# Layer 0's second score pass: the mask copied into the score banks by ScalarE instead of added by TensorE

**Profiler page.** One profiled execution on the slowest core, in us unless ns is written; L12 is line 12 of the kernel. 1 busy time (PEld: TensorE's weight loads), 2 busy tenths in 40 slices (PEclk: granted clock), 3 DMA queues, 4 the chain that ended last, 5 costly groups with the idle time before them and its releaser, 6 DMA issues.

```text
span 990.4 us, 13959 instructions
## 1 busy us (share of the span) xinstructions
PE 742.4 (75%) x4615; PEld 495.8 (50%) x4615; DVE 543.3 (55%) x1329; ACT 317.9 (32%) x655; POOL 346.5 (35%) x541
## 2 busy tenths in 40 slices
PE   1578999899887399998167777887786308999960
PEld 1344565556443156665124444454445308999960
DVE  1447767777763433333256767767764614555522
ACT  0204533444334122221023334433361103555520
POOL 7705446536633600001762554453301160000015
PEclk9769999999998599999558888988996557999995
DMA  7572676548691222221162443233600024364415
GB/s 244 138 204 76 191 222 207 155 154 253 189 369 47 69 75 86 89 92 58 50 166 70 104 119 84 72 101 83 173 13 1 11 81 152 128 196 139 155 38 159
DMA packets 106168, 124.22 MB, mean 125 GB/s; under 512 B 10692, under 2 KB 92108, under 8 KB 106050
## 3 DMA queue, kind: packets, MB, share of 16 engines
q1 hardware_dynamic: 95362, 106.15, 35.7%
q0 software_dynamic: 4608, 12.45, 4.2%
q10 hardware_dynamic: 6128, 4.73, 1.6%
HBM read 73.95 MB, written 49.41 MB: 125 GB/s over the span
## 4 chain that ended last, share of the span: by engine, by line
PE 61%; DVE 12%; issue 8%; POOL 7%; DMA 6%; ACT 3%; SPq 1%; ACTq 1%; POOLq 0%; DVEq 0%
PE ps L1180 7%; PE ps L1261 7%; PE ps L1247 6%; PE ps L963 5%; PE ps L1007 5%; DVE mx L1304 5%; PE ps L946 4%; PE ps L990 4%; PE ps L1195 3%; PE ps L1015 3%; PE ps L993 3%; PE ps L966 2%; PE ps L937 2%; PE ps L916 2%; ACT prob L763 2%
## 5 line engine op out<-in xcount | busy, mean ns | idle before, releaser
L763 ACT ACTIVATE prob<-ps 128x512 f32<-128x512 f32 x256 | 138.1, 596 | 264.5 <-PE ps L993 151.8
L1304 DVE TENSOR_REDUCE mx<-ps 128x2 f32<-128x512 f32 x256 | 166.1, 685 | 63.1 <-PE ps L966 40.4
L963 PE MATMUL ps<-qk 97*128 97x256 bf16 x512 | 104.3, 288 | 32.5 <-DVE mx L1304 20.2
L1007 PE MATMUL ps<-prob,v 128*32 128x256 f32 x1024 | 88.3, 423 | 24.7 <-DVE oT L1332 16.0
L990 PE MATMUL ps<-qk 100*128 100x256 bf16 x512 | 94.5, 278 | 4.8 <-issue 3.0
L963 PEld LDWEIGHTS ps<-qk 97*128 97x128 bf16 x512 | 38.4, 99 | 100.0 <-DVE mx L1304 69.4
L575 POOL DMA_INDIRECT xn_all<-y_tiles,y_slot x32 | 31.0, 969 | 132.3 <-DMA y_tiles<-prob 123.5
L1180 PE MATMUL ps<-w_place,prob 128*128 x156 | 75.4, 606 | 1.5 <-ACT prob L850 1.5
L1261 PE MATMUL ps<-w,hT_high 128*128 128x256 f32 (+1 forms) x384 | 69.9, 283 | 0.0
L706 POOL DMA_INDIRECT ctxT<-slots_out,slot x16 | 16.0, 1002 | 153.1 <-DMA slots_out<-eo 148.5
L990 PEld LDWEIGHTS ps<-qk 100*128 100x128 bf16 x512 | 47.4, 100 | 38.4 <-issue 18.8
(11 more groups left out here) (199 smaller groups left out, 1367.5 us busy)
## 6 DMA issues: line engine op xcount, KB each, us to landing
x_lists<-gate SPq DMA_DIRECT2D x16, 1024.0 KB, 9.3
w_raw<-in_w SPq DMA_DIRECT2D x16, 1024.0 KB, 6.0
k_parts<-ks SPq DMA_DIRECT2D x16, 384.0 KB, 2.7
q_parts<-qs SPq DMA_DIRECT2D x16, 384.0 KB, 2.8
qk<-q_parts SPq DMA_DIRECT2D x32, 192.0 KB
qk<-k_parts SPq DMA_DIRECT2D x32, 192.0 KB
prob<-x_lists SPq DMA_DIRECT2D x39, 128.0 KB, 2.0
y_tiles<-prob SPq DMA_DIRECT2D x39, 128.0 KB, 1.7
```

What stands on the lines that cost most here:

```text
L763: ins = act.activation(prob[:, u % 4, 2 * half:2 * half + 2, :], ps[2 * (u % 2) + half][:, :].rearrange("p (h s) -> p h s", h=2), ACT.Exp, ...
L963: ins = pe.matmul(bank[:, j * S:(j + 1) * S], qk[0:ROW_MASK + 1, b.p, 0, h, c * P:(c + 1) * P], qk[0:ROW_MASK + 1, b.p, 1, h, :], start=(j ...
L1007: ins = pe.matmul(pv_bank[32 * j:32 * j + 32, 0:S], v[:, b.p, c, g * HG + j, :], prob[:, u % 4, j, :], start=(c == 0), stop=(c == QC - 1), ...
L1304: dve.tensor_reduce(mx[:, c, 2 * pair:2 * pair + 2], mps[k % 2][:, :].rearrange("p (h s) -> p h s", h=2), AX_X, ALU.max).then_inc(s["mx_do ...
```

**Timings so far.**

| | before |
| --- | --- |
| time, median of 3 runs (lowest to highest) | 991.61 us (991.02 to 992.47) |
| the profiled execution's own time | 992.1 us |
| its span in the profile | 990.4 us |
| TensorE busy with products | 742.4 us (75%) |
| VectorE busy | 543.3 us (55%) |
| ScalarE busy | 317.9 us (32%) |
| GpSimd busy | 346.5 us (35%) |
| layer 0's second score pass | 67.97 to 309.7 us of the span |

**Reference program.**

```python
def _L0_xattn_ref(queries, keys, values, mask, Wq, bq, Wk, bk, Wv, bv, Wo, bo):
    ...
    energy = jnp.einsum('nqhd,nkhd->nhqk', q, k)
    energy = jnp.where(mask == 0, jnp.float32(-1e+20), energy)
    attn = jax.nn.softmax(energy / jnp.sqrt(jnp.float32(E)), axis=3)
    out = jnp.einsum('nhqk,nkhd->nqhd', attn, v).reshape(B, Q, E)
    return out @ Wo.T + bo
...
x = x + _L0_xattn_ref(_layernorm(x, axis=-1), ctx_1024, ctx_1024, mask_Bx1xSxS2_ik1, ...)
x = x + _L0_ffn_ref(_layernorm(x, axis=-1), ...)
x = x + _L1_xattn_ref(_layernorm(x, axis=-1), ctx_1024, mask_BxS2_bf1, ...)
x = x + _L1_ffn_ref(_layernorm(x, axis=-1), ...)
```

**Patch.** In layer 0 the identity product at the end of each pair of score products is gone. ScalarE instead copies the mask tile, repeated for the two heads, into a bank (`seed`) once the exponential has read it, and the score products accumulate on it (`start=False`). The copies for unit u + 2 follow the exponentials of unit u in ScalarE's order; those of units 6 and 7 seed units 0 and 1 of the next batch. The scores of a bank wait for its own copy. A new semaphore tells of the first half's exponential, and at the start four identity products with `start=True` write the four banks once. Layer 1 computes as before.

```diff
@@ exp
                 for half in range(2):
                     ins = act.activation(prob[:, u % 4, 2 * half:2 * half + 2, :],
                                          ps[2 * (u % 2) + half][:, :].rearrange("p (h s) -> p h s", h=2), ACT.Exp, scale=SCALE[layer])
-                ins.then_inc(s["exp_done"], 1)
+                    ins.then_inc(s[("exp_first", "exp_done")[half]], 1)
+
+            def seed(b, u):
+
+                if u == 0:
+                    act.wait_ge(s["mask_k_ready"], b.n + 1)
+                for half in range(2):
+                    if b.n * UNITS + u >= 2:
+                        act.wait_ge(*((s["exp_done"], b.n * UNITS + u - 1 + ST_CREDIT) if half else (s["exp_first"], b.n * UNITS + u - 1)))
+                    act.activation(ps[2 * (u % 2) + half][:, :].rearrange("p (h s) -> p h s", h=2),
+                                   mask_k[:, b.p, u % QC:u % QC + 1, :].broadcast_to([P, 2, S]), ACT.Copy).then_inc(s["st_seeded"], 1)
+
+            def exp_and_seed(b, u, layer, more):
+                exp(b, u, layer)
+                if layer == 0 and u + 2 < UNITS:
+                    seed(b, u + 2)
+                elif layer == 0 and more:
+                    seed(b.plus(1), u + 2 - UNITS)
...
@@ ScalarE, prologue
                 load_max(Batch(layer * B // 2, 0))
+                if layer == 0:
+                    act.wait_ge(s["st_bits"], 4)
+                    for u in range(2):
+                        seed(Batch(0, 0), u)
...
@@ ScalarE, iteration (each exp(b, u, layer) alike)
-                exp(b, 0, layer)
-                exp(b, 1, layer)
+                exp_and_seed(b, 0, layer, more)
+                exp_and_seed(b, 1, layer, more)
...
@@ TensorE, scores
                 if half == 0:
                     if u == 0:
                         pe.wait_ge(m_loaded[b.p], b.use * 16 + 16)
-                        if layer == 0:
-                            pe.wait_ge(s["mask_k_ready"], b.n + 1)
-                    pe.wait_ge(s["exp_done"], b.n * UNITS + u - 1 + ST_CREDIT)
+                    if layer == 1:
+                        pe.wait_ge(s["exp_done"], b.n * UNITS + u - 1 + ST_CREDIT)
+                if layer == 0:
+                    pe.wait_ge(s["st_seeded"], (b.n * UNITS + u) * 2 + half + 1)
                 bank = ps[2 * (u % 2) + half]
                 for j in range(2):
                     h = g * HG + 2 * half + j
                     ins = pe.matmul(bank[:, j * S:(j + 1) * S], qk[0:ROWS, b.p, 1, h, c * P:(c + 1) * P],
-                                    qk[0:ROWS, b.p, 0, h, :], start=(j == 0), stop=(layer == 1), skip_group_check=True)
-                if layer == 0:
-                    ins = pe.matmul(bank[:, :].rearrange("p (h s) -> p h s", h=2), ident16[:, :],
-                                    mask_k[:, b.p, c:c + 1, :].broadcast_to([P, 2, S]), start=False, stop=True, skip_group_check=True)
+                                    qk[0:ROWS, b.p, 0, h, :], start=(layer == 1 and j == 0), stop=True, skip_group_check=True)
...
@@ TensorE, prologue
                     pe.wait_ge(s["ident_done"], 4)
+                    for n in range(4):
+                        pe.matmul(ps[n][:, :].rearrange("p (a n) -> p a n", a=4), ident16[:, :],
+                                  ident16[:, :].rearrange("p (o n) -> p o n", o=1).broadcast_to([P, 4, P]),
+                                  start=True, stop=True, skip_group_check=True).then_inc(s["st_bits"], 1)
                     pe.wait_ge(s["ctx_in0"], 16)
```

More of the change, by code:

```diff
@@ L262, in build @@
             max_psum mx_done m_chain mT_psum mT_ready m_written
-            st_ready exp_done pv_done o_read o_chain o_ready oproj resid
+            st_bits st_seeded st_ready exp_first exp_done pv_done o_read o_chain o_ready oproj resid
             rt_stats rt_ln rt_rstd rt_xn rt_T rt_Tcopy rt_copy rt_lg rt_lgcopy
@@ L804, in iteration @@
                     list_norm(at - 1)
-                exp(b, 2, layer)
+                exp_and_seed(b, 2, layer, more)
                 if prep:
@@ L809, in iteration @@
                     q_high(b2)
-                exp(b, 3, layer)
-                exp(b, 4, layer)
+                exp_and_seed(b, 3, layer, more)
+                exp_and_seed(b, 4, layer, more)
                 if prep:
@@ L816, in iteration @@
                         write_max(b.plus(1))
-                    exp(b, u, layer)
+                    exp_and_seed(b, u, layer, more)
                     if listing and u == 5:
```

**Estimate beforehand.** TensorE was taken to mostly set the pace of layer 0's full batches, with VectorE close behind. Savings of 8 us less 2.6 in the last batch gave about -5 us: 986.5 us, range 978 to 996.

**Outcome.** The kernel now needs 0.69% more time.

The changed kernel takes 1000.52 us (median of 5, 996.63 to 1001.53) against 992.47 us before (5 runs): ratio 1.0069, 95% interval 1.004 to 1.0098, so about 7 us slower (8 us by the medians) where 5 us faster was forecast. In the profiled execution the last residual of layer 0's attention is added at 327.40 us instead of 316.82, 10.6 us later; 2.6 us come back at the end, in the last mixture of experts, which the change does not touch, and the span is 998.4 instead of 990.4 us.

A forecast was written before the change was run, and what follows sets the result against it.

The forecast's parts named there:

- The head of a full batch gains: Units 0 to 3 of a layer 0 full batch: 1.75 us saved on TensorE, of which VectorE leaves about 1.2.
- A pair of copies: ScalarE, layer 0: the two added mask copies of a unit take about 1.05 us.
- In units 4 to 7 something is lost: End of a full batch: ScalarE cannot go below 1.08 + 1.05 = 2.13 us per unit, so nothing gained, some lost.
- 1 us saved per full batch: Layer 0's seven full batches: net saving of 1 us each, 7 in all.
- In units 4 to 7 exponentials start 1.55 us apart: Units 4 to 7 of a full batch: spacing of exponentials before the change, 1.55 us, against 2.13 us with the copies.
- 1 more in the first batch: Layer 0's first batch, which starts at the lower clock: 1 us more saved.
- +2.6: Last batch, without maxima: six pairs of copies cost up to 3.5 us, less about 0.9 saved at its slow start.
- The chances: Whole kernel: faster 0.6, within 0.2% 0.15, slower 0.25.
- the strongest way to be slower: ScalarE's pace in units 4 to 7, later maxima load, TensorE's lower clock: 1 us per batch, about 1000 us; slower 0.25.

**Why the prediction was wrong.**

The prediction was about 5 us faster; the kernel became about 7 us slower (1000.52 against 992.47 us, ratio 1.0069, 1.004 to 1.0098).

**The main cause.** The change puts ScalarE's copies for unit 0 of the next batch ahead of the last exponential of this one in ScalarE's order. In the batch compared, the second full one, the first copy waits 1.05 us for GpSimd's mask, the two take about 1.1 us more, and TensorE waits 2.07 us for the last exponential instead of 0.61. In this wait the granted clock falls to half, from 2.4 to 1.2 GHz, and the eight products with the value weights take 3.78 us instead of 1.99. With the mask made about 1.2 us earlier and all else as changed, the kernel took 992.35 us, 0.9% less than the changed kernel beside it (1001.01 us) and level with the kernel before (0.9993, 0.9954 to 1.0032). So the wait for the mask is what made the change a loss. With the copies for units 0 and 1 of the next batch behind the last exponential, and all else as changed, the kernel took 983.74 us against 993.20 for the kernel before on that chip (ratio 0.9853, 0.9801 to 0.9906). That is 1.5% less by the ratio and 1.0% by the medians. So the copies' own place counts too: with them ahead of the last exponential the change gains nothing, even without the wait.

**The clock carries a large part.** Eight products that nobody reads, put into TensorE's wait, made the changed kernel 0.75% faster (993.81 against 1001.01 us side by side): the mean product with the value weights fell from 620 to 392 ns. In the batch compared, the products behind the last exponential take 2.7 us more, of 3.07 us that are lost there, at a granted clock of 0.61 instead of 1.00. The Trainium skill, page "TensorE: Matmul & The Clock Gate", section "HAM oscillation — how this bites in real kernels", tells of a matmul kernel in which TensorE's wait for a DMA sends it back to the lower clock at every tile. The trace agrees in that the clock falls again in each of batches 1 to 5 (0.90 granted), here with waits for ScalarE of 2.07 us at most. But the long wait is not needed for the fall: in two of these five batches the clock fell before it, behind waits of 0.81 and 0.66 us, and with the copies moved it was 0.89 from 68 to 316 us as with the change, though the kernel was faster.

**Steps that held.**
- The head of a full batch gains: 1.2 us were forecast, and in the batch compared it was 0.73 us up to the scores of unit 4, with VectorE's maxima between.
- A pair of copies was put at 1.05 us and took 1.12. In the last batch the exponentials start 2.0 us apart instead of 1.55, with 2.13 forecast.
- In units 4 to 7 something is lost: 0.65 us.

**Steps that failed.**
- "1 us saved per full batch". The step weighed ScalarE's time per unit, 2.13 us, but not what its copies wait for. The copies that follow units 6 and 7 belong to the next batch, whose mask is not ready yet. In the batch compared -0.73 + 0.65 + 3.07 = +3.0 us came of it; over batches 1 to 5 it was 171.6 against 165.6 us, 1.2 us per batch more, as the kernel before also lost clock in four of them. (From residual to residual batches 1 to 6 of before last 27.1 to 34.9 us, not 32 to 36.)
- "In units 4 to 7 exponentials start 1.55 us apart". That is so only from unit 4 to unit 5; the next two steps of that batch are 2.03 and 3.55 us. With the change they are 2.53, 2.47 and 3.22 us, more than the 2.13 of the sum, because other instructions of ScalarE (0.63 and 0.62 us) stand between as well, and in the last step the wait for the mask.
- "1 more in the first batch". From its first exponential to its residual it became longer, 32.1 us and in a second trace of the changed kernel 30.3 us, against 29.1 before; the wait for the mask is 1.53 us in both. The granted clock differs between the two (0.84 and 0.94), so how much of it is the change's is not shown.
- "+2.6" for the last batch: it cost 0.8 us (24.97 against 24.16). From the first exponential to the last it takes 2.67 us more, where the sum had 3.5, and the first one comes 1.85 us sooner behind the batch before, where the sum had 0.9 saved at the start.
- The chances. The forecast named the lower clock after longer waits as the strongest way to be slower, at about 1000 us, and gave it 0.25. The kernel before had already lost clock in four of batches 1 to 5 (0.95 granted), which spoke for more. That 1000 us was hit is partly luck: of the three causes named there, ScalarE's pace and the clock were right, but the wait for the mask was not named, and the later load of the maxima was none: TensorE waited for it once, 2.6 us, against 1.9 before.

**What stays open.** The wait for the mask was also put alone into the kernel before (992.14 us, ratio 0.9964, 0.992 to 1.0009), but there the mask was ready 1.0 to 1.6 us ahead of the last exponential in batches 1 to 5, so that run does not say what such a wait costs. Whether the clock falls more because of the longer waits or because the identity products between the waits are gone was not separated. With the copies moved, TensorE still runs slow behind many batches (553 ns for the mean product with the value weights). That kernel and the changed one were measured on different chips, each against the kernel before; how the 2.3% between them (0.9853 / 1.0082 = 0.977; 1.5% by the medians) divides into waits and clock was not separated either.

**What to carry to other kernels.**

When work moves to an idle engine, write down for each moved instruction what it waits for and which instruction stands behind it in that engine's order: work for the next batch goes behind the last result that another engine is waiting for. An engine with spare time on average can still hold up the one that has none. And when work is taken from TensorE beside short waits, look at the granted clock around those waits before counting the products saved as time saved. A wait costs something only where it really holds the instruction behind it.

**What the runs showed of the hardware.**

Less work on TensorE, with longer waits, came with a lower clock: 198 to 200 products per batch at 0.90 granted, against 214 to 216 at 0.95 to 1.00. No single wait of TensorE in the batch compared was longer than 2.07 us. Eight added products in a wait of that length, 1.90 us together in one batch of that trace, paid for themselves: 993.81 against 1001.01 us. VectorE's first step in splitting the maxima (128x32) took 1.21 us in six batches of before, where GpSimd's addition of the bias began 0.1 us ahead of it, and 0.19 us with the change, where that addition began 1.6 us behind it; why is not shown.
